# Reordering weight, image and store requests of a fused GroupNorm / ConvNeXt-style MLP / squeeze-excite kernel

**Trace summary.** How to read it: one execution, slowest core, us unless ns; L and a number is a source line. 1 busy time by engine, 2 the same in 40 slices (tenths; PEclk the granted TensorE clock), 3 DMA queues, 4 the chain that set the end, 5 groups by cost and what they waited for, 6 DMA issues and landing times.

```text
span 2389.0 us, 26311 instructions
## 1 busy us (share of the span) xinstructions
PE 2289.3 (96%) x9876; PEld 1826.0 (76%) x9876; DVE 1852.1 (78%) x2209; ACT 1374.2 (58%) x1480; POOL 108.7 (5%) x108
## 2 busy tenths in 40 slices
PE   5889999999999999999999999999999999999995
PEld 4667787777877777777887678777787777877784
DVE  7878688886887868786878868788688786878755
ACT  4666535773367724776357653576535773368621
POOL 0000000000000000000000000000000000000000
PEclk8999999999999999999999999999999999999997
DMA  6687757767576757675586565856757776567642
GB/s 234 222 299 244 262 190 287 227 239 254 195 261 226 259 191 258 237 265 205 193 306 255 183 220 197 337 195 218 261 193 286 242 240 238 207 249 255 249 148 106
DMA packets 174990, 557.55 MB, mean 233 GB/s; under 512 B 32400, under 2 KB 40848, under 8 KB 141584
## 3 DMA queue, kind: packets, MB, share of 16 engines
q1 hardware_dynamic: 149168, 507.60, 60.2%
q10 hardware_dynamic: 25696, 48.26, 5.6%
HBM read 483.94 MB, written 71.74 MB: 233 GB/s over the span
## 4 chain that ended last, share of the span: by engine, by line
PE 53%; issue 19%; DVE 11%; DMA 10%; ACT 4%; POOL 1%; SPq 0%; ACTq 0%; DVEq 0%; POOLq 0%
PE products L655 17%; PE products L657 17%; PE products L658 17%; DMA wr<-w_dram 3%; DMA out<-grp 3%; PE small L569 2%; ACT grp L757 2%; DVE xstat L1107 1%; DVE a_lo L1016 1%; DVE grp L1042 1%; DVE grp L1090 1%; DMA r_dram<-scal 1%; DVE sq L1168 1%; DMA m_dram<-scal 1%; DMA m_all<-m_dram 1%
## 5 line engine op out<-in xcount | busy, mean ns | idle before, releaser
L655 PE MATMUL products<-a_hi,wr 128*128 128x512 f32 x3168 | 1254.8, 396 | 36.7 <-DMA wr<-w_dram 22.4
L657 PE MATMUL products<-a_hi,wr 128*128 128x512 f32 x3168 | 1239.6, 391 | 0.0
L658 PE MATMUL products<-a_lo,wr 128*128 128x512 f32 x3168 | 1237.8, 391 | 0.0
L655 PEld LDWEIGHTS products<-a_hi,wr 128*128 128x128 f32 x3168 | 598.5, 189 | 221.3 <-issue 72.8
L725 ACT ACTIVATE a_hi<-grp 128x1536 fp32r<-128x1536 f32 x288 | 427.2, 1486 | 516.4 <-PE products L658 269.1
L1016 DVE TENSOR_TENSOR a_lo<-grp,a_hi 128x1536 fp32r<-128x1536 f32 x288 | 504.9, 1753 | 279.1 <-ACT a_hi L725 271.7
L658 PEld LDWEIGHTS products<-a_lo,wr 128*128 128x128 f32 x3168 | 597.8, 189 | 126.5
L657 PEld LDWEIGHTS products<-a_hi,wr 128*128 128x128 f32 x3168 | 598.2, 189 | 118.9
L741 ACT ACTIVATE grp<-grp,vec 128x512 f32<-128x512 f32 x384 | 284.2, 806 | 98.0 <-DVE grp L1076 97.8
L702 ACT ACTIVATE grp<-products,vec 128x512 f32<-128x512 f32 x384 | 236.8, 678 | 25.4 <-DMA out<-grp 15.0
L1042 DVE TENSOR_TENSOR grp<-grp 128x1536 f32<-128x1536 f32 x128 | 224.2, 1752 | 30.5 <-DMA out<-grp 27.7
(11 more groups left out here) (101 smaller groups left out, 547.7 us busy)
## 6 DMA issues: line engine op xcount, KB each, us to landing
wr<-w_dram SPq DMA_DIRECT2D x249, 1152.0 KB, 8.2
grp<-in_x SPq DMA_DIRECT2D x64, 768.0 KB, 12.8
grp<-in_x SPq DMA_DIRECT2D x32, 1536.0 KB, 13.5
out<-grp ACTq DMA_DIRECT2D x60, 768.0 KB, 10.2
xs<-in_x SPq DMA_DIRECT2D x42, 512.0 KB, 5.7
bc<-r_dram SPq DMA_DIRECT2D x64, 256.0 KB, 5.1
xs<-in_L_conv_W SPq DMA_DIRECT2D x35, 384.0 KB, 14.3
sq<-in_L_conv_W SPq DMA_DIRECT2D x32, 384.0 KB, 12.8
```

The lines of the kernel that those rows point to most:

```text
L655: nc.tensor.matmul(acc, hi, a_hi[:, a, c, :], start=(fresh and c == 0), stop=False, skip_group_check=True)
L657: nc.tensor.matmul(acc, lo, a_hi[:, a, c, :], start=False, stop=False, skip_group_check=True)
L658: mm = nc.tensor.matmul(acc, hi, a_lo[:, a, c, :], start=False, stop=(c == HALF - 1), skip_group_check=True)
```

**Timings so far.**

| | us |
|---|---|
| median of 3 executions | 2388.77 |
| lowest to highest | 2387.86 to 2395.18 |
| the profiled execution, its own time | 2390.72 |
| its span in the profile | 2389.0 |
| PE busy in the span | 2289.3 (96%) |
| DVE / ACT busy | 1852.1 (78%) / 1374.2 (58%) |
| mean granted TensorE clock, of full speed | 0.985 |

**Reference program.**

```python
x = x + L0(gn(x))       # gn: GroupNorm, 32 groups, eps 1e-5
x = x + L1(gn(x))

def L0(v):              # per position, over the 768 channels
    h = gelu(layernorm(v @ W1.T + b1) * g1 + beta1)
    h = gelu(layernorm(h @ W2.T + b2) * g2 + beta2)
    return h @ W3.T + b3

def L1(v):              # squeeze and excite
    s = v.mean(axis=(2, 3)) @ W.T + b
    return v * clip(s / 6 + 0.5, 0, 1)[:, :, None, None]
```

**Change tried.** In pairs after the first: in jobs 1 to 3 the chunk of step 2 is requested ahead of the first tile's turned variance, and that of step 3 behind the second tile's broadcast (in step 4) instead of in step 3. The load of a pair's second image moves from step 8 of the pair before to step 2 of job 0. The excite operations of the second half of the previous image are moved one place forward (the first to job 1, step 7), and the send follows them directly, ahead of `high(n, 3)` and `ln_var(n - 1, 0)`. In every fast job behind a fast one the first of the three planes of `copy_out(n, 2)` goes ahead of the first GELU, the other two stay in step 5.

```diff
@@ SyncE
                     if n > 0 and fast(n - 1):
                         if k == 2:
+                            if fast(n) and q > 0:
+                                load_chunk(chunk_at(n, 2) + LEAD)
                             turn_var(n - 1, 0)
...
                         if k == 4:
                             store_rstd(n - 1, 1)
                             spread_rstd(n - 1, 1)
+                            if fast(n) and q > 0:
+                                load_chunk(chunk_at(n, 3) + LEAD)
...
-                    if fast(n):
+                    if fast(n) and not (q > 0 and r > 0 and k in (2, 3)):
                         last = chunk_at(n, k) + LEAD
...
-                    if (r, k) == (5, 8) and nxt:
-                        load_x(2 * q + 3)
+                    if (r, k) == (0, 2) and q > 0:
+                        load_x(2 * q + 1)
@@ ScalarE
-            def copy_out(n, which):
+            def copy_out(n, which, planes=range(HALF)):
...
-                for o in range(HALF):
+                for o in planes:
...
                         if r == 2 and q > 0:
-                            excite(2 * q - 1, 3, 4)
+                            excite(2 * q - 1, 4, 5)
                         high(n, 2)
...
                     if k == 2:
                         copy_out(n, 0)
                         if r == 2 and q > 0:
-                            excite(2 * q - 1, 4, 5)
+                            excite(2 * q - 1, 5, 6)
+                            send(2 * q - 1, 1)
                         high(n, 3)
                         if late:
                             ln_var(n - 1, 0)
-                        if r == 2 and q > 0:
-                            excite(2 * q - 1, 5, 6)
-                            send(2 * q - 1, 1)
...
                         if late:
                             high(n, 6)
+                            copy_out(n, 2, range(1))
                             gelu(n - 1, 0)
...
                     if k == 5:
-                        copy_out(n, 2)
+                        copy_out(n, 2, range(1 if late else 0, HALF))
...
                         square(n, 2)
+                        if r == 1 and q > 0:
+                            excite(2 * q - 1, 3, 4)
```

**Outcome.** Run time went down by 1.4%.

| | before, us | after, us |
|---|---|---|
| median of 4 executions | 2388.32 | 2356.51 |
| lowest to highest | 2385.52 to 2395.18 | 2355.24 to 2357.67 |
| span in the profile | 2389.0 | 2353.7 |
| mean granted clock | 0.985 | 0.986 |

The ratio is 0.9862 with a 95% interval of 0.9841 to 0.9884: 31.8 us less. The forecast was 2375 us, with 2364 to 2390 as its range.

The account below looks back on a forecast made before the run. It took TensorE, busy for 96% of the span, to bound the kernel, so only its idle time could be won: 2388.8 - 9 (weight chunks) - 6 (product banks), about 2374, stated as 2375 us, range 2364 to 2390.

Parts of the forecast that it names:

- the two terms: In the steady part, idle time of TensorE won back: 9 us of chunk waits and 6 us of bank waits.
- waits for weights: Nine TensorE waits for weight chunks in the steady part, 12.0 us, of which 9 us would be won.
- waits for a product bank: Seven TensorE waits for a bank ScalarE had not copied out, one in each pair, 8.6 us; 6 would be won.
- the order of the chunks within a job: SyncE's order, said to cause the chunk waits; with it changed, the fourth chunk would go out some 8 us earlier.
- Chunks at the start of a pair: Chunks requested at 1224.63 stood behind the second image's load; this wait would go too, within the 9 us.
- The danger it named: Third chunk, chained to the second broadcast, lands after step 6 begins: 2 us in 21 jobs, about 2416 us; slower 0.10.

**Why the prediction was right in kind and wrong in size.**

- **Faster, and by which end.** It said that TensorE bounds the kernel at 96% busy and that only its idle time could be won. Right in the main: 24.1 us of idle time in the steady part fell to 0.1 us. But TensorE's busy time fell too, from 2289.3 to 2279.5 us over the whole span; that the clock adds to it (below) was not counted.
- **The main cause.** The kernel went from 2388.3 to 2356.5 us. Two moves of SyncE's requests make the whole gain: the weight chunks of steps 2 and 3 around the layer norm's small transfers, and the second image's load behind the chunks of the next pair. Together they took 2355.7 us against 2388.6, a ratio of 0.9865 where the whole change had 0.9862; alone they gave 18.6 and 14.5 us.
- **The step that failed: the sizes of the two terms.** The prediction took 9 of 12.0 us of waits for weights and 6 of 8.6 us of waits for a product bank, as if a part would stay, with nothing in the trace that would hold it. All of it went. It also counted waits by the idle column alone, which shows each some 0.16 us too short. From start to start of matmuls the weight waits were 15.8 us, of which 2.3 us at 376 us, ahead of the stretch it had summed, and the bank waits 9.7 us. So the terms 9 + 6 = 15 us measured 25.5.
- **A term put at nothing.** The waits for the sum of squares of the layer norm, 3.5 us in the idle column and 4.2 from start to start, stood in the same trace, were left out without a reason, and went too: 29.6 us of gaps in all (the parts are rounded).
- **The term left out: the clock.** Behind three of the waits at the starts of pairs, 2.0 to 2.3 us long, TensorE's granted clock was 0.50 (1.2 instead of 2.4 GHz) for 3.4 us, 1.7 us lost each, 5.1 us in all. With the waits gone, these went. 29.6 + 5.1 = 34.7 us, of the 37.1 us by which the steady part got shorter; the start-up, by one more half-clock stretch, was 1.8 us longer, which leaves the 35.3 us between the two profiled spans.
- **Which move wins which wait.** It laid the weight waits first of all to the order of the chunks within a job. Only three of its nine, 2.1 of 12.0 us, lay there; the other six, 9.9 us, stood at the starts of pairs. The order within jobs did pay, 18.6 us alone, but by way of the waits for banks and for sums of squares. With it alone 11.3 us of weight waits stayed.
- **Chunks at the start of a pair.** It said that they stood behind the second image's load. Right (and that load itself waited for an output store, up to 12.8 us). With the load alone moved, those waits vanished; with it alone put back, the kernel took 2371.5 us, 15 us more.
- **The product-bank waits.** It took them for one in each pair; there were two in pairs 2 and 4, one in pairs 3, 5 and 6, and none in the other two. It called them a chain from a late output store, with the next copy behind a GELU, and won them back with ScalarE's new order, an earlier store and one plane copied ahead of the GELU. The chain was right as far as it went, but it left out why the GELU was late: in all five waits at step 6 its input had waited for the broadcast of the layer norm's result. And the remedy was not what counted. The store was late because the chunk of step 2, held behind the variance while the DMA engines stood still for 7.5 us, was then requested 0.6 us ahead of it: the stores took 10.1 and 11.0 us to land, and 3.5 and 5.4 us with the order changed. With that chunk alone moved, the bank waits were gone and the kernel took 2374.7 us, 13.9 less. With the chunk order alone and ScalarE as before, the bank waits were gone; without ScalarE's part the kernel was as fast as with it. Alone on the old order that part did give 11.2 us: it mends the same waits from the other end, so the two gains are not added.
- **The danger it named.** A third chunk (for step 6) that comes after that step begins, in jobs 1 to 3 of seven pairs: 2416 us. Its working was right where it can be compared. Placed on before's time line, 13.2 us later, the second broadcast of the job that it looked at went out at 1045.9 us, where it had said 1046 to 1048, with the chunk right behind it, and in the fourth job of a pair (job 3) that chunk was requested 3 to 6 us later than before, where it had said about 5. But each still landed in time. By the landing times, the third chunk was there 1.0 to 6.8 us before its step in the 21 jobs before, and 0.0 to 2.3 us after; the longest wait left is 0.1 us. So it was close: with the image load left where it was, three such waits of 0.2 to 0.7 us were seen, two of them in the third job, none near 2 us. The small transfers did meet an emptier queue. The waits of SyncE for the layer norm's stored result (rstd) to land fell from 184.0 us before to this, after:

```profile
SPq L451 <- DMA r_dram<-scal: 52.4, 41, 2.7
```

**What to carry to other kernels.**

In a queue that waits in program order, a large transfer whose buffer is already free belongs ahead of a small one that waits for another engine's result, and small ones on a latency chain belong ahead of the large ones not yet due (here the second half made the small ones land sooner, but no run shows that it gave time, and it used up the slack of the chunk put back); look for stretches in which the DMA engines stand still and then run full. A wait for one engine's copy may be made by another queue's traffic, so two edits that each remove it are worth one. On a bound engine with many short waits, sum the gaps from start to start, and look at the granted clock behind each of the longest.

**What was not expected of the hardware.**

- A wait of only 2.0 to 2.3 us can cost more than itself: three of the seven at the starts of pairs were followed by 3.4 us at half clock, four were not, two of which were as long (2.1 and 2.2 us). With the chunk order alone it was two of seven, and with the chunk of step 2 alone three of seven. In the half-clock stretch the matmuls start 0.42 to 0.43 us apart, otherwise 0.23. The Trainium skill, "TensorE: Matmul & The Clock Gate", Part 1, gives 426.7 ns for 512 columns at 1.2 GHz, and the trace agrees; at 2.4 GHz it gives 215.7 ns, and here, with a weight load for each matmul, it is 227.
- A stored 2 KB (the layer norm's rstd, 64 of them) took a median of 4.9 us to land before, among chunks of 1152 KB and output stores, and 1.5 us after, with the large requests out of its way; 1.8 us with the chunk order alone.
- Two output stores of 768 KB took 10.1 and 11.0 us to land with a chunk requested 0.6 us ahead of them, and 3.5 and 5.4 us with that chunk moved into a lull of the DMA engines.
